# Edge messages summed by one-hot matmuls: one-hots per group, packed tile flags, plain fp32 for all tiles

### What is the reference?

```python
x = layernorm(x + experts(x, ...))                     # 1250 nodes x 512
# the part that the change touches: 20000 edges, sorted by dst, 64 paths of 32 columns
x1 = x[src].reshape(-1, 16, 32); x2 = edge_attr.reshape(-1, 16, 32)
contrib = coeff[None, :, None] * x1[:, i1, :] * x2[:, i2, :]
edge_out = zeros.at[:, i3, :].add(contrib)
out = zeros.at[dst].add(edge_out.reshape(-1, 512))
x = layernorm(x + out)
```

### What was edited?

One-hots are made once a group, one group ahead, into a double buffer with two windows each: 8 squares (one a tile, with the destination as bias) and a relu for each window, on ACT. POOL's step that made the differences (DIF) is gone, and so are HI and LO: all 8 tiles are multiplied in plain fp32. The tile flags of a group and window are packed into one integer by DVE before the loop; TensorE loads two such integers for the next group during this one and tests bits by remainder. TensorE's waits for one-hots and for products stand ahead of the window pass, and its wait for a read bank is gone from the first two windows. DVE adds the sums of the chunk two before ahead of a chunk's products, where it had added those of the chunk before after them. After the loop, the last two chunks' sums are added between parts of the combining.

```diff
-SPLIT = 2
-FIRST, OTHER = 2, 1
...
-        DIF = keep["shared"][:, G * D:].bitcast(FP16).rearrange("p (a g n) -> p a g n", a=2, g=G)
-        S = sb("S", [P, FIRST + OTHER, G, P])
+        S = sb("S", [P, 2, 2, G, P])
+        bits = sb("bits", [1, NG, NT + 1], I32)
-        HI = sb("HI", [P, SPLIT, CW], F32R)
-        LO = sb("LO", [P, SPLIT, CW], F32R)
...
         @block.gpsimd
         def _(pool):
-            def places(g, half):
-                pool.wait_ge(dif_used, g + 1)
-                ends = keep["dstF"][:, bass.ds(g * G, G)]
-                nc.gpsimd.tensor_tensor(DIF[0:EP, half, :, :], iota_f[0:EP, :].unsqueeze(1).broadcast_to([EP, G, P]), ends.unsqueeze(2).broadcast_to([EP, G, P]), ALU.subtract).then_inc(dif_ready, 1)
-            def indices(g, half):
+            def gather(g, half):
...
+                for j in range(G):
                     nc.gpsimd.indirect_dma_start(out=X1[0:EP, half, j, :], out_offset=None, in_=dram["x_mid"],
...
+            gather(0, 0)
+            nc.gpsimd.iota(iota_i, [[1, NP]], base=0, channel_multiplier=0).then_inc(iota_made, 1)
+            pool.wait_ge(iota_made, 1)
+            nc.gpsimd.tensor_copy(iota_w, iota_i).then_inc(iota_ready, 1)
+            gather(1, 1)
             nc.gpsimd.memset(SUM[:, ZA:NT, :], 0.0).then_inc(sum_zeroed, 1)
...
+            with pool.Fori(1, NG // 2) as turn:
                 for half in range(2):
...
+                    gather(turn * 2 + half, half)
         @block.vector
...
+            step(nc.vector.tensor_scalar(negdst[:, :], negdst[:, :], -1.0, None, ALU.mult))
+            dve.sem_inc(negated, 1)
...
+            nc.vector.memset(bits[:, :, :], 0)
+            for j in range(G):
+                last = nc.vector.memset(weight[:, j:j + 1], float(2 ** j))
+            step(last)
+            step(nc.vector.tensor_tensor(spread, keep["present"][:, :, :].rearrange("p w (g k) -> p w g k", k=G), weight.unsqueeze(1).unsqueeze(1).broadcast_to([1, NT, NG, G]), ALU.mult))
+            step(nc.vector.tensor_reduce(packed, spread, AX.X, ALU.add))
+            step(nc.vector.tensor_copy(bits[:, :, 0:NT].rearrange("p g w -> p w g"), packed))
+            dve.sem_inc(bits_ready, 1)
+            dve.wait_ge(iota_ready, 1)
             nc.vector.memset(SUM[:, 1:ZV, :], 0.0).then_inc(sum_zeroed, 1)
...
                 for c in range(NC):
                     off = paths[0]
+                    if c < 2 and half == 0:
+                        with dve.If(turn > 0):
+                            add_sums(c + 2)
+                    else:
+                        if c == 2 and half == 0:
+                            with dve.If(turn < 1):
+                                dve.wait_ge(sum_zeroed, 3)
+                                dve.sem_inc(waited_v, 1)
+                        add_sums((c + 2) % NC)
...
                     if (half, c) != (1, NC - 1):
                         paths[0] = load_paths((c + 1) % NC)
...
-                    dve.wait_ge(low_ready, g * NC + c + 2)
...
-                    if c >= 1:
-                        add_sums(c - 1)
-                    elif half:
-                        add_sums(NC - 1)
...
-                        next_windows()
+                    if c == 1:
+                        windows_of(dve, span, g)
             groups(dve, products)
...
             dve.wait_ge(res_loaded, 32)
...
+            combine(0, 0, PC // 2)
+            add_sums(2)
+            combine(0, PC // 2, PC)
+            combine(1, 0, PC)
+            add_sums(3)
+            combine(2, 0, PC)
+            combine(3, 0, PC)
...
         @block.scalar
         def _(act):
...
+            def onehot(g, w, slot, which, ready):
+                at = act.snap(made, min_val=0, max_val=PAIRS)
+                for j in range(G):
+                    ins = nc.scalar.activation(SQ[0:EP, j, :], iota_w[0:EP, bass.ds(w * P, P)], ACT.Square, bias=negdst[0:EP, bass.ds(g * G + j, 1)])
+                ins.then_inc(squares, 1)
+                act.wait_ge(squares, at + 1)
+                act.sem_inc(waited_a, 1)
+                nc.scalar.activation(S[0:EP, slot, which, :, :], SQ[0:EP, :, :], ACT.Relu, bias=1.0, scale=-1.0).then_inc(ready, 1)
+                act.drain().then_inc(squares_read, 1)
+                act.wait_ge(squares_read, at + 1)
+                act.reg_add(made, made, 1)
+            def group_onehots(g, slot):
+                windows_of(act, ahead, g)
+                lo, hi = bounds(act, ahead)
+                onehot(g, lo, slot, 0, first_ready)
+                with act.If(hi - lo > 1):
+                    act.reg_add(done, ahead[0], 1)
+                    onehot(g, act.snap(done, min_val=1, max_val=NT - 1), slot, 1, second_ready)
...
+            group_onehots(0, 0)
+            def group(g, half, turn):
...
+                for c in range(NC):
+                    act.wait_ge(products_ready, (g + 2) * NC + c + 1)
+                    act.wait_ge(sums_ps, act.snap(before, min_val=0, max_val=PAIRS) + 2)
...
+                    if c == 0 and half == 0:
+                        group_onehots(g + 1, 1)
+                    if c == 0 and half == 1:
+                        with act.If(turn < NG // 2 - 1):
+                            act.reg_add(ahead_g, turn * 2, 2)
+                            group_onehots(act.snap(ahead_g, True, min_val=2, max_val=NG - 2), 0)
+                            act.sem_inc(waited_a, 1)
                     with act.If(hi - lo > 2):
...
+            groups(act, group)
...
         @block.tensor
         def _(pe):
...
+            def window(g, c, w, half, which, flags):
+                here = pe.snap(flags, min_val=0, max_val=2 ** G - 1)
                 bank = ps[:, bass.ds((w % 2) * NC + c, 1), :].rearrange("p a n -> p (a n)")
-                pe.wait_ge(products_ready, (g + 2) * NC + c + 1)
-                pe.wait_ge(onehot_ready, at + 2)
-                pe.wait_ge(sums_read, at + 1)
                 nc.tensor.matmul(bank, zero16[0:EP, :], zrow16[0:EP, :], start=True, stop=True)
-                for first in range(0, G, G // 2):
-                    tiles = range(first, first + G // 2)
-                    with pe.If(pe.snap(sum(here[j] for j in tiles), min_val=0, max_val=G // 2) > 0):
+                for tiles in (range(0, G // 2), range(G // 2, G)):
+                    with pe.If(here % 2 ** (G // 2) > 0 if tiles[0] == 0 else here >= 2 ** (G // 2)):
                         for j in tiles:
...
+                            with pe.If(here % 2 ** (j + 1) >= 2 ** j):
+                                onehot = S[0:EP, half, which, j, :]
+                                nc.tensor.matmul(bank, onehot, PR[0:EP, c % 2, j, :], start=False, stop=True, skip_group_check=True)
...
             def sums(g, half, turn):
...
+                lo, hi = bounds(pe, span[half])
+                with pe.If(hi - lo > 1):
+                    pe.reg_add(seconds, seconds, 1)
                 for c in range(NC):
-                    window(g, c, lo, c % FIRST)
+                    pe.wait_ge(first_ready, g + 1)
+                    pe.wait_ge(products_ready, (g + 2) * NC + c + 1)
+                    window(g, c, lo, half, 0, flags[half][0])
                     with pe.If(hi - lo > 1):
...
+                        with pe.If(hi - lo < 3):
+                            pe.reg_add(next_w, span[half][0], 1)
+                            pe.wait_ge(second_ready, pe.snap(seconds, min_val=1, max_val=NG))
+                            window(g, c, pe.snap(next_w, min_val=1, max_val=NT - 1), half, 1, flags[half][1])
...
+                    if half == 0:
+                        if c == 0:
+                            windows_of(pe, span[1], g + 1)
+                        if c == 1:
+                            flags_of(g + 1, 1)
+                    elif c < 2:
+                        with pe.If(turn < NG // 2 - 1):
+                            pe.reg_add(next_g, turn * 2, 2)
+                            following = pe.snap(next_g, True, min_val=2, max_val=NG - 2)
+                            if c == 0:
+                                windows_of(pe, span[0], following)
+                            if c == 1:
+                                flags_of(following, 0)
+                            pe.reg_add(pairs, pairs, 0)
+            windows_of(pe, span[0], 0)
+            flags_of(0, 0)
             groups(pe, sums)
```

More of the change, by code:

```diff
@@ L614, in messages_block @@
         block = ctx.enter_context(nc.Block())
+        bits_ready = sem("bits_ready")
+        PAIRS = NT * NG * NC
         def windows_of(eng, regs, g):
@@ L666, in indices @@
                 pool.wait_ge(idx_ready, g + 1)
-                pool.sem_inc(waited, 1)
-            def gather(half, tiles):
-                for j in tiles:
+                pool.sem_inc(waited_p, 1)
+                for j in range(G):
                     nc.gpsimd.indirect_dma_start(out=X1[0:EP, half, j, :], out_offset=None, in_=dram["x_mid"],
```

(110 more changed lines are left out.)

39 lines of the change are left out of this document (17 added, 22 removed).

### What did one profiled run look like?

The page is one execution under the profiler, slowest core; times in us unless marked ns, Lnnn a source line. Parts: engine busy times, 40 slices in busy tenths (PEclk is TensorE's granted clock), DMA queues, the critical chain, the costliest instruction groups (busy, mean ns, idle before and its releaser), DMA issues. The chain is left out here.

```text
span 1900.4 us, 24957 instructions
## 1 busy us (share of the span) xinstructions
PE 1629.1 (86%) x6714; PEld 920.6 (48%) x6725; DVE 1022.4 (54%) x2282; ACT 453.9 (24%) x516; POOL 622.3 (33%) x333
## 2 busy tenths in 40 slices
PE   7999999999999999999992778888778787878860
PEld 7988746654665466546651333333333333333320
DVE  7988211112111111111226887888788797887778
ACT  2011001111001001100113323343243444543430
POOL 0000000010001001100117768777667757657420
PEclk7999999999999999999996888889898988988895
DMA  1001001010101010102013333333333322323301
GB/s 59 0 0 50 2 1 50 1 51 0 50 1 51 0 51 1 33 19 94 1 45 117 101 98 119 102 108 98 96 105 117 96 93 89 101 94 110 99 11 54
DMA packets 71947, 112.52 MB, mean 59 GB/s; under 512 B 26955, under 2 KB 27206, under 8 KB 71882
## 3 DMA queue, kind: packets, MB, share of 16 engines
q1 hardware_dynamic: 36042, 70.40, 10.3%
q0 software_dynamic: 35840, 41.15, 7.7%
HBM read 106.18 MB, written 5.18 MB: 59 GB/s over the span
## 5 line engine op out<-in xcount | busy, mean ns | idle before, releaser
L889 PE MATMUL psb<-PR,S 125*128 125x512 f32 x1016 | 530.6, 674 | 10.7 <-issue 8.7
L208 POOL TENSOR_TENSOR X<-X,GATED 128x512 f32<-128x512 f32 x40 | 50.8, 1269 | 946.7 <-ACT GATED L250 946.7
L889 PEld LDWEIGHTS psb<-PR,S 125*128 125x128 f32 x1016 | 211.2, 216 | 270.9 <-issue 270.4
L684 POOL TENSOR_TENSOR LO<-PR,HI 125x1024 fp32r<-125x1024 f32 x80 | 261.5, 3269 | 206.6 <-ACT HI L849 206.4
L401 DVE TENSOR_TENSOR BIASED<-ps,BB 128x512 f32<-128x512 f32 x80 | 55.3, 692 | 493.2 <-PE ps L541 493.2
L756 DVE TENSOR_TENSOR PR<-X,shared_kept 125x256 f32 x640 | 297.1, 539 | 30.6 <-issue 22.4
L756 DVE TENSOR_TENSOR PR<-X 125x256 f32 x640 | 303.2, 548 | 0.0
L672 POOL DMA_INDIRECT X<-x_mid,IDX x160 | 255.9, 1599 | 56.5 <-issue 39.1
L493 PE MATMUL ps<-AT,HH 128*128 128x512 f32 (+1 forms) x600 | 207.7, 360 | 5.6 <-DVE large L369 2.9
L493 PE MATMUL ps<-AT,HL 128*128 128x512 f32 (+1 forms) x600 | 204.0, 354 | 0.0
L880 PE MATMUL psb<-zrow16b 125*128 125x512 bf16 x116 | 49.2, 424 | 170.0 <-DVE PR L756 77.0
(11 more groups left out here) (132 smaller groups left out, 1411.7 us busy)
## 6 DMA issues: line engine op xcount, KB each, us to landing
shared_kept<-in_edge_attr SPq DMA_DIRECT2D x10, 2000.0 KB
X<-in_edge_attr SPq DMA_DIRECT2D x10, 2000.0 KB
W<-in_Wl SPq DMA_DIRECT2D x8, 1024.0 KB, 5.0
W<-in_Wr SPq DMA_DIRECT2D x8, 1024.0 KB, 5.5
X<-x_mid,IDX POOLq DMA_INDIRECT x160, 5.4
X<-in_x SPq DMA_DIRECT2D x2, 1024.0 KB, 9.3
BB<-in_bl SPq DMA_DIRECT2D x8, 256.0 KB, 6.0
x_mid<-XT SPq DMA_DIRECT2D x2, 1024.0 KB, 4.2
```

The costliest lines, as they stand in the source:

```text
L684: nc.gpsimd.tensor_tensor(LO[0:EP, :, :], PR[0:EP, c % 2, G - SPLIT:G, :], HI[0:EP, :, :].bitcast(F32), ALU.subtract).then_inc(low_ready, 1)
L889: nc.tensor.matmul(bank, onehot, rows, start=False, stop=True, skip_group_check=True)
```

### How fast was the old version?

| what | us |
|---|---|
| median of 3 runs | 1903.52 (1901.16 to 1911.68) |
| profiled execution: span | 1900.4 (no separate device time is listed for it) |
| first matmul of the messages loop starts | 1031.17 |
| last products of the loop end (chunk 80), the load that follows them is issued | 1835.01 |
| whole span, busy: PE / DVE / ACT / POOL | 1629.1 / 1022.4 / 453.9 / 622.3 |
| POOL, rests LO (line 684), 80 times | 261.5 busy, 3269 ns each |
| POOL, indirect gathers (line 672), 160 times | 255.9 busy, 1599 ns each |
| ACT, rounded parts HI (line 849), 80 times | 83.1 busy, 1039 ns each |
| ACT, one-hots: squares (827) and relus (831), 116 times each | 133.0 and 122.6 busy |
| DVE, products (line 756), 1280 times | 600.3 busy |
| DVE, adding banks to SUM (line 735), 116 times | 78.7 busy, 121.0 idle before, 107.5 of it for TensorE |
| TensorE, closing one-column matmuls (line 895), 116 times | 20.5 busy |

### What happened to the run time?

Faster: a run takes 9.7% less time than it did.

The kernel after takes 1718.45 us, the median of 4 runs (1717.0 to 1719.87), against 1903.05 us for the kernel before (1901.16 to 1911.68, 4 runs). The ratio is 0.9033, with a 95% interval of 0.9005 to 0.9061: 184.6 us less, where 80 us less had been forecast.

The account below looks back on a forecast made before the run. TensorE was taken to bind: products 595 us, openings and closings 66 and gaps 46 made 707, plus 15 a 722 us loop, 85 less than before; with the head 4 us longer, 1823 us, range 1800 to 1862.

Parts of the forecast that it names:

- the bound and the clock: Messages loop after: DVE needs under 7 us of 8.8 us a chunk, so TensorE binds and stays at full clock.
- The strongest way to a slower kernel: TensorE keeps 0.522 us a record in fp32: loop about 836 us, kernel 1933 us; chance of slower 0.04.
- The head: Part before the messages loop: grows by some 4 us, because DVE clears SUM after the first gathers.
- ScalarE's one-hots: ACT's work in the messages loop: falls to under 100 us of one-hots, made a group ahead.
- the 836 us given for a slow loop: Loop at TensorE's old pace: 1352 records are 706 us, with openings, closings and issue about 836 us.
- the stretch called TensorE's busiest: Messages loop before: TensorE busy for 158.64 of 200 us in its busiest stretch, at a granted clock of 0.91.
- the sum for the loop after, 722 us: Whole messages loop after: 707 us of TensorE work and gaps plus 15 us, 85 us less than before.
- The gaps between passes, 46 us: TensorE idle between its passes in the loop after: some 46 us, near the issue idle of before.
- The openings and closings, 66 us: The 116 opening and closing matmuls of TensorE's passes in the loop: about 66 us.
- The products, 0.88 us each: TensorE's 676 fp32 tile products in the loop: 0.88 us each, 595 us, from 6 products in 5.41 us.
- 15 us for path loads and a cold start: Added to the loop's 707 us: path loads at turn boundaries and a cold clock at the start, 15 us.
- taken as 807 us: Messages loop before the change: about 807 us, 80 chunks of 10.1 us.

### Why was the prediction right in direction and too small?

**The main cause.** The time fell because TensorE is now fed without a break: elementwise work on GpSimd no longer holds up VectorE (DVE), and nothing stands between TensorE's passes. TensorE's messages loop went from 815.4 to 624.4 us, although its tile products grew from 508 in fp32 and 168 split ones to 676 in fp32. The largest part is the split of two of eight tiles into a rounded part and a rest. With it alone taken out of the kernel before, the kernel took 1816.44 us, where the one before took 1908.32 us on that chip, and 84.2 of the loop's 191.0 us were gone. With it put back into the kernel after (and with it one buffer fewer for one-hots, and the old order of the gathers), the time rose from 1718.45 to 1867.71 us. The next is a small step on GpSimd, iota minus destinations, 1.9 us once a group of tiles: added alone to the kernel after, with no reader, it made 1766.32 us, 45.9 us of it in the loop. Reading the tile flags ahead shortens the loop of the kernel without the split by 29.4 us and is worth 48 us in the kernel after (1766.03 us with the loads put back). DVE's new order of additions took 20.2 us off (1789.98 to 1769.76 us), 11.2 of them in the loop. Making the one-hots a group ahead was not shown to save time by itself: in the old kernel without the split, TensorE waited 2.9 us for them in all.

**How GpSimd costs TensorE time.** DVE's 16 product instructions of a chunk take 5.45 us alone and 8.10 us with the 1.9 us step beside them, and an addition of 0.69 us stands ahead of them. TensorE's pass over eight tiles takes 7.11 us. So only the slow chunk leaves TensorE idle, for 2.1 us. In the kernel before, a rest of 2.3 to 7.2 us stood beside nearly each chunk's products as well: the products took 600 us in all and take 436 now. The Trainium skill ("SBUF — State Buffer", section "Who interferes with whom") says that a DVE instruction with two SBUF inputs contends with a GpSimd instruction that reads SBUF, and calls the use of the ports that they share an exclusive lock. The runs agree in kind: one product beside the step of 1.90 us took 3.06 us in place of 0.41, so the step cost DVE 2.65 us; and in 16 chunks of the kernel before it was the rest that stood, 6.6 to 7.2 us in place of 2.3. Which of the two engines stands did not follow from whose stream of instructions had begun first.

**Right: the bound and the clock.** The prediction said that DVE would come near 5.45 us a chunk, that TensorE would bind, and that its clock would return to full speed. The trace shows 5.45 us, a DVE that waits 1.07 us for TensorE in each steady chunk, and a granted clock of 1.00 where it had been 0.91. The strongest way to a slower kernel, that TensorE keeps its old 0.522 us a record, needed the slow clock to stay; a record takes 0.446 us of busy time now. The head was right too: the loop starts 2.9 us later (1034.05 for 1031.17), for 4 forecast. ScalarE's one-hots came to 102 us, just over the "under 100" that was said. Two smaller readings were off and changed nothing in the forecast: the 836 us given for a slow loop are more than their terms (706, 66 and 46 are 818, or 833 with the 15 us for path loads and the start), and the stretch called TensorE's busiest, 158.64 of 200 us, was not, since from 1100 to 1300 us it was busy for 163.15.

**Wrong: the sum for the loop after, 722 us where 624.4 was measured.** The step that failed is the pricing of what stands between the products.
- *The gaps between passes, 46 us, "near the issue idle of before".* They are gone: 0.5 us of issue remains before openings. The prediction kept as a cost what the change takes away in two parts: with the split alone out of the kernel before, 48.0 us of issue became 20.0, and with the flags read ahead too, 0.4. With the loads put back into the kernel after at each pass the loop was 49 us longer, all in groups with two windows, whose short passes of one to three products did not hide a load.
- *The openings and closings, 66 us.* They were priced near their busy time (0.57 us a pair; 0.38 and 0.17 us in the trace after), though matmuls overlap. In a gapless stream the pair costs 0.24 us, 28 us for 116.
- *The products, 0.88 us each.* That came from one run of records with the tail of its last. The pitch is 0.86 us (6.87 us for eight), 14 us less in all.
- *15 us for path loads and a cold start.* The path loads vanished: the move ahead of the additions hides them behind a wait. The first group cost 12.5 us more than another (10.23 in place of 7.11 us a chunk), so the size was near, but by luck: only about 4 us of it is the slow clock, and 7.85 us is a wait that the prediction did not have, TensorE for DVE's products and DVE for GpSimd, which clears SUM behind its gathers.

Together: 676 products at 0.859 are 581 us, 28 for passes and 12 for the first group make 621, against 624.4 measured. Another 8 us of the miss are in the loop before, taken as 807 us: that is the time to the end of the last pass but one (1838.1 us), and the whole loop takes 815.4.

**What stays open.** About 20 of the 191 us of the loop, or 9 us counted to the kernel's end, were not assigned to a single part: one-hots in every chunk, the wait for read banks and smaller waits. The place of GpSimd's gathers was not tried alone. The effects do not add: flags ahead were worth 29 us of the loop in one kernel and 49 in the other. That a stall costs less where something else would have stalled anyway fits this, but was not shown. The kernels between before and after were run once each, on three chips on which the kernel before took 1896.2 to 1908.32 us, so a difference of under some 10 us between their times says little.

### What carries over to other kernels?

Ask not only what an instruction costs on its own engine, but whom it holds up: here a 1.9 us GpSimd step that nothing waited for cost about 2.6 us each time it ran, because the engine beside it fed the one that bound. When a change makes an engine's work continuous, price its small instructions by their pitch in a continuous stretch, not by busy time, and do not carry the old gaps over. A second precision path that saves matmul time can lose more than it saves by its preparation on other engines: here it saved TensorE 67 us (an estimate from 0.40 us for each of 168 products), and the kernel was 149 us slower with it.

### What did the runs show of the hardware?

- GpSimd's gathers did not slow DVE's products: in the kernel after, a chunk's products took 5.39 to 5.52 us, with gathers beside them (47 chunks) and without (33). Of the gathers, 61 of the 62 that lay wholly beside products took 1.2 to 1.5 us, against 1.21 us for one alone. Others, that ended after the products, took up to 3.8 us, as the one below; why is not shown.

```profile
1211.31 5.45 DVE L744 TENSOR_TENSOR PR<-X,shared_kept 125x256 f32 x16
...
1214.12 3.72 POOL L662 DMA_INDIRECT X<-x_mid,IDX  x1 [0.30 <-issue]
```

- A load of eight flags into TensorE's registers at each pass left no idle time behind passes of five or more fp32 products, and 0.2 to 2.8 us behind passes of one to three (28 passes, 26 us in all).
- An fp32 product of 512 columns has a pitch of 0.86 us at a granted clock of 1.00; an fp32r one followed the one before it by 0.23 us.
- TensorE's idle times cost more than themselves where the clock fell. In the kernel with fp32, flags ahead and DVE's order, eight products took 8.82 us after an idle time of 2.45 us (granted clock 0.67 from 1162 to 1166 us) and 7.03 us in the next pass, at 1.00. The fall did not come each time: in the kernel with the difference step, eight products followed five idle times of 2.13 to 2.16 us, and took 8.82 us once and 7.13 us four times.
